# The order of x_high and x_low: by joint, or as x has it, with TensorE stepping over three joints

## What was changed

x_high and x_low now lie in the order of x: for each time step, the three joints of the chunk, in place of for each joint its 128 time steps. ScalarE and GpSimd thus read x in runs of three neighbours (the next run starts 68 bytes after the last one) and write in the same order. TensorE reads the moving operand as `c v t`: the elements of one joint lie 12 bytes apart (8 in the chunk of two joints). The result in PSUM has the same order as before, and all that follows is unchanged.

```diff
         def by_joint(r, k):
             v0, vs = VCH[k]
-            return xb[r][:, :, :].rearrange("c b (t v) -> c b v t", v=V)[:, :, v0:v0 + vs, :]
+            return xb[r][:, :, :].rearrange("c b (t v) -> c b t v", v=V)[:, :, :, v0:v0 + vs]
 
         def chunk(buf, k):
             vs = VCH[k][1]
-            return buf[:, :, 0:vs * T].rearrange("c b (v t) -> c b v t", t=T)
+            return buf[:, :, 0:vs * T].rearrange("c b (t v) -> c b t v", v=vs)
...
+                def of_joints(buf, kb):
+
+                    return buf[:, kb, 0:w].rearrange("c (t v) -> c v t", t=T)
+
                 for kb in range(CB):
-                    ins = three(ps_s[q % 2][:, 0:w], (rwh[:, kb, cols], rwl[:, kb, cols]),
-                                (xh[k % 2][:, kb, 0:w], xl[k % 2][:, kb, 0:w]), kb == 0, kb == CB - 1)
+                    ins = three(ps_s[q % 2][:, 0:w].rearrange("c (v t) -> c v t", t=T),
+                                (rwh[:, kb, cols], rwl[:, kb, cols]),
+                                (of_joints(xh[k % 2], kb), of_joints(xl[k % 2], kb)), kb == 0, kb == CB - 1)
                 ins.then_inc(s1_full[q % 2], 1)
```

## What the kernel has to compute

```python
def _conv1x1(w, b, x):
    return jnp.einsum('oc,nctv->notv', w, x) + b[:, None, None]

xm = x.mean(axis=2)
def subset(Ai, c1w, c1b, c2w, c2b, c3w, c3b, rw, rb):
    inp = _conv1x1(rw, rb, x)                       # 256 -> 256 channels, 48 x 128 x 17 points
    x1 = jnp.einsum('rc,ncv->nrv', c1w, xm) + c1b[:, None]
    x2 = jnp.einsum('rc,ncv->nrv', c2w, xm) + c2b[:, None]
    m = jnp.tanh(x1[:, :, :, None] - x2[:, :, None, :])
    Af = jnp.einsum('or,nruv->nouv', c3w, m) + c3b[:, None, None]
    Af = Af * alpha[0] + Ai[None, None]
    return jnp.einsum('ncuv,nctv->nctu', Af, inp)
y = jax.vmap(subset)(A, ...).sum(0)
y = jax.nn.relu(gbn_s[:, None, None] * y + gbn_b[:, None, None] + x)
# then two dilated temporal convolutions, a max pool and a 1x1 branch on y, each from a 1x1
# convolution; concatenated, + x, relu
```

## The kernel as it stood

| | before |
|---|---|
| median of 3 runs | 4017.53 us (4014.05 to 4019.68) |
| the profiled execution | 4024.8 us, span 4023.0 us |
| TensorE matmul (PE) busy | 3683.4 us, 92% |
| VectorE (DVE) busy | 3066.7 us, 76% |
| ScalarE (ACT) busy | 2567.3 us, 64% |
| GpSimd (POOL) busy | 1463.7 us, 36% |
| mean granted clock of TensorE | 0.961 |

### One profiled run, no edit

The page is one execution under the profiler, slowest core; times in us unless marked ns, Lnnn a source line. Parts: engine busy times, 40 slices in busy tenths (PEclk is TensorE's granted clock), DMA queues, the critical chain, the costliest instruction groups (busy, mean ns, idle before and its releaser), DMA issues.

```text
span 4023.0 us, 114014 instructions
## 1 busy us (share of the span) xinstructions
PE 3683.4 (92%) x45792; PEld 3345.7 (83%) x45792; DVE 3066.7 (76%) x5020; ACT 2567.3 (64%) x4657; POOL 1463.7 (36%) x1012
## 2 busy tenths in 40 slices
PE   6999999899999999899989999999989999899996
PEld 5888888888888888888888888888878888888885
DVE  3677777777877777787787787777777777787787
ACT  3566666666666666666666666666666666666664
POOL 3433333334333343333333343333333433333330
PEclk9999999999999999999999999999999999999998
DMA  7787788777886788777877788778877778677873
GB/s 249 230 254 220 236 249 253 231 239 235 251 254 216 235 247 253 225 244 242 251 241 231 232 252 252 218 237 251 252 229 241 236 238 258 207 240 245 252 222 122
DMA packets 903284, 952.64 MB, mean 237 GB/s; under 512 B 19534, under 2 KB 656434, under 8 KB 890422
## 3 DMA queue, kind: packets, MB, share of 16 engines
q1 hardware_dynamic: 902710, 944.71, 75.4%
HBM read 511.70 MB, written 432.93 MB: 235 GB/s over the span
## 4 chain that ended last, share of the span: by engine, by line
issue 63%; POOL 24%; PE 9%; DVE 3%; ACT 1%; POOLq 1%; DMA 1%; DVEq 0%; SPq 0%; ACTq 0%
POOL x_sum L392 13%; POOL x_low L379 7%; POOL h_low L397 4%; PE ps_inp L737 2%; PE ps_inp L738 1%; PE ps_inp L739 1%; PE ps_tr L788 1%; DVE z L643 1%; PE ps_tr L773 1%; DMA inpT<-inp_by_row 1%; PE ps_c L737 0%; DVE z L651 0%; PE ps_c L738 0%; PE ps_c L739 0%; PE ps_m L737 0%
## 5 line engine op out<-in xcount | busy, mean ns | idle before, releaser
L737 PE MATMUL ps_inp<-x_high,rw_high 128*128 128x384 f32 (+1 forms) x3456 | 1221.0, 353 | 275.9 <-POOL x_low L379 248.8
L379 POOL TENSOR_TENSOR x_low<-x,x_high 128x768 fp32r<-128x768 f32 (+1 forms) x288 | 625.9, 2173 | 1806.3 <-ACT x_high L425 1806.3
L738 PE MATMUL ps_inp<-x_low,rw_high 128*128 128x384 f32 (+1 forms) x3456 | 1158.2, 335 | 0.0
L739 PE MATMUL ps_inp<-x_high,rw_low 128*128 128x384 f32 (+1 forms) x3456 | 1156.5, 335 | 0.0
L434 ACT ACTIVATE inp<-ps_inp,derived 128x384 f32<-128x384 f32 (+1 forms) x1104 | 612.0, 559 | 740.4 <-PE ps_inp L739 735.5
L737 PEld LDWEIGHTS ps_inp<-x_high,rw_high 128*128 128x128 f32 x3456 | 671.1, 194 | 368.6 <-issue 291.5
L738 PEld LDWEIGHTS ps_inp<-x_low,rw_high 128*128 128x128 f32 x3456 | 673.9, 195 | 0.0
L739 PEld LDWEIGHTS ps_inp<-x_high,rw_low 128*128 128x128 f32 x3456 | 670.3, 194 | 0.0
L479 ACT ACTIVATE h<-ps_h,derived 64x136 f32<-64x136 f32 x1536 | 565.3, 368 | 158.4 <-PE ps_h L739 142.1
L617 DVE TENSOR_SCALAR inp<-ps_inp,derived 128x384 f32<-128x384 f32 (+1 forms) x624 | 370.7, 594 | 256.0 <-PE ps_inp L739 245.6
L631 DVE COPY yT<-ps_tr 113x512 f32<-113x512 f32 x384 | 264.2, 688 | 375.3 <-PE ps_tr L788 373.8
(11 more groups left out here) (60 smaller groups left out, 5880.2 us busy)
## 6 DMA issues: line engine op xcount, KB each, us to landing
inpT<-inp_by_row SPq DMA_DIRECT2D x384, 1024.0 KB, 8.3
inp_by_row<-inp SPq DMA_DIRECT2D x480, 576.0 KB, 4.8
x<-in_x SPq DMA_DIRECT2D x96, 1088.0 KB, 8.0
out<-x SPq DMA_DIRECT2D x96, 748.0 KB, 5.8
inp_by_row<-inp SPq DMA_DIRECT2D x96, 384.0 KB, 4.2
out<-x SPq DMA_DIRECT2D x48, 680.0 KB, 5.8
inp_by_row<-yT SPq DMA_DIRECT2D x6, 832.0 KB, 8.6
inpT<-in_rw SPq DMA_DIRECT2D x1, 768.0 KB, 4.0
```

The source lines that it names most:

```text
L379: nc.gpsimd.tensor_tensor(chunk(xl[k % 2], k), by_joint(r, k), chunk(xh[k % 2], k).bitcast(F32), ALU.subtract).then_inc(xl_ready, 1)
L737: nc.tensor.matmul(out, w[0], a[0], start=first, stop=False)
L738: nc.tensor.matmul(out, w[0], a[1], start=False, stop=False)
L739: return nc.tensor.matmul(out, w[1], a[0], start=False, stop=last)
```

## Measured

| | before | after |
|---|---|---|
| median | 4018.61 us (4 runs, 4014.05 to 4024.29) | 5344.67 us (4 runs, 5343.14 to 5345.81) |
| span of the profiled execution | 4023.0 us | 5343.4 us |
| TensorE matmul busy | 3683.4 us | 5183.7 us |
| span less that busy time | 339.6 us | 159.7 us |
| ScalarE busy | 2567.3 us | 2451.6 us |

A forecast was written before the change was run, and what follows sets the result against it. TensorE, busy 92% of the span, was taken to bound the kernel; 0.62 + 0.14 = 0.76 us x 48 samples = 36 us off gave 3980 us if the matmuls keep their pace, range 3930 to 4800 us.

The forecast's parts named there:

- The step that failed: First convolution on TensorE: matmuls of 384 columns keep their pace of 0.173 us each despite the stepped read.
- The strongest case for the other side: TensorE's moving operand read every 12 bytes streams at 1.5 times 0.173 us, adding about 850 us; chance four in ten.
- The gain that was forecast: Turn of each sample, first chunk: x_high 0.62 us and x_low 0.14 us shorter, 0.76 us x 48 samples = 36 us.
- the rate of h_low: GpSimd's contiguous h_low, 2.65 ns per element; x_low at that rate takes 2.04 us, 0.14 less.
- the clock gives those 15 us: TensorE right after the wait: a shorter wait may shorten the stretch of 0.52 us matmuls, gaining a little more, unsized.

## Review

### Why the prediction of a gain was wrong

**The step that failed.** The forecast was 3980 us, on the condition that the matmuls keep their pace when TensorE reads every third element of x_high and x_low in place of neighbours. They do not. A matmul of 384 columns with a step of 12 bytes takes 0.34 us to the next one instead of 0.173, and one of 256 columns with a step of 8 bytes 0.23 us instead of 0.118. TensorE, busy 92% of the span before, had no room for it. This is the main cause of 4018.6 to 5344.7 us: with TensorE's step alone put into the kernel before, the kernel took 5394.97 us, and with the step alone taken out of the changed kernel it took 3965.25 us.

**The sum.** The convolution has 8640 matmuls of 384 columns and 1728 of 256; 8640 x (0.340 - 0.173) us + 1728 x (0.228 - 0.118) us = 1633 us. The measured busy time of TensorE rose by 1500 us. Taken from start to start over the whole execution, idle time left out, the matmuls of 384 columns went from 1678 to 3021 us and those of 256 from 231 to 408 us, 1519 us together, and the other matmuls took some 20 us less. So before the change not all matmuls had the pace of 0.173 us: the mean was 0.194. In part this is the stretch right behind the wait of each sample, where even neighbours took 0.32 us: the granted clock was 0.50 there, the lower of its two levels (1.2 against 2.4 GHz). How much of the difference each kind of slower matmul makes was not worked out. Less idle time takes another 180 us off: 1500 - 180 = 1320 us, the difference of the two profiled spans (5343.4 - 4023.0).

**The strongest case for the other side was the right one, but mis-sized.** It put the pace of the stepped read at 1.5 times and the time at about 4830 us, with a chance of four in ten; the factor is 1.97, and the measured time lay above the whole range. The range ended at 4800 us, below even the 4830 us of that case. The factor was picked, not read from a row: before the change every moving operand on TensorE was a row of neighbours, so nothing in that profile bounded it from above. With a factor of two, the same sum would have given 4018 - 36 + 8640 x 0.173 + 1728 x 0.115 = about 5675 us, above the measured time; but that factor is known only from the result. Where a likely term has no row to size it, the range has to stay open far beyond the guess.

**The gain that was forecast is real.** With the order of x_high and x_low alone changed, the kernel took 3965.25 us against 4018.39 (ratio 0.9866, interval 0.9849 to 0.9882): 53 us less, where 36 were forecast. x_high is ScalarE's rounded copy of a chunk of x, and x_low is what GpSimd finds as x - x_high. Over all chunks of three joints they took, before:

```profile
L379 POOL TENSOR_TENSOR x_low<-x,x_high 128x768 fp32r<-128x768 f32 x240 | 551.7, 2299 | 1517.4 <-ACT x_high L425 1517.4
L425 ACT ACTIVATE x_high<-x 128x768 fp32r<-128x768 f32 x240 | 378.3, 1576 | 17.3 <-DVE derived L593 13.0 <-DMA x<-in_x 2.5
```

With the new order these means were 1997 and 997 ns. For the first chunk of a sample, the only pair that TensorE waits for, x_high fell from 1.55 to 0.98 us (0.57 less, 0.62 forecast) and x_low from 2.18 to 1.92 (0.26 less; 0.14 was forecast from the rate of h_low, an instruction of fewer elements): 0.83 us x 48 = 40 us. In the profiled executions TensorE's idle time fell by 43.5 us (339.6 to 296.1; 38 of them are waits for x_low), and its busy time by 15 us, with a granted clock of 0.968 instead of 0.961. That the clock gives those 15 us, as the forecast held possible, fits but was not tested apart. In the changed kernel even less of the wait is left (121.1 us): x_high and x_low run on beside the matmuls before them, which now take longer.

**The clock does not explain the loss, and it tells something about the limit.** The stretches right after the wait, in the kernel before and in the changed kernel (columns: stretch, its length in us, busy time of PE, PEld, DVE, ACT and POOL with counts, granted clock, DMA share, GB/s):

```profile
2027.00:2030.00 3.00, 2.99 (x11) 3.00 (x11) 2.96 (x6) 0.58 (x1) 0.98 (x1) 0.50 0.02 5
```

```profile
2058.00:2061.00 3.00, 2.63 (x8) 2.46 (x9) 2.90 (x6) 0.19 (x1) 0.91 (x2) 0.50 0.48 135
```

Both are at a granted clock of 0.50, after TensorE had been idle for 4.50 and 1.89 us. In the first, the matmuls of 384 neighbours follow each other at 0.32 us instead of 0.173:

```profile
2027.81 0.52 PE L739 MATMUL ps_inp<-x_high,rw_low 128*128 128x384 f32 x1
2028.13 0.52 PE L737 MATMUL ps_inp<-x_high,rw_high 128*128 128x384 f32 x1
```

In the second, the stepped matmuls follow each other at 2059.22 - 2058.88 = 0.34 us, the same as at the full clock, while the matmuls on y, which read neighbours, take 0.22 us instead of 0.13. Over all 48 samples, the first unit (six matmuls) behind the wait has a mean pace of 0.311 us before the change and 0.341 after it, the later chunks 0.174 and 0.340. So at both levels of the clock the stepped read goes at about 384 / 0.34 = 1130 elements per us and partition, and TensorE's granted clock does not set that pace. What does was not shown.

**Two neighbours and four.** With a step of 8 bytes, and with runs of two elements and a gap of two, the matmuls use two elements of each 16 bytes, and both ran at half rate here (0.340 and 0.347 us for 384 columns), while runs of four ran at 0.177 us. The Trainium skill, page "SBUF — State Buffer", section "Specifications (TRN2)", gives lines of 16 bytes in SBUF and asks for at least two hits for each line for the full bandwidth. The size of 16 bytes agrees with the runs of four; the two hits do not, and for TensorE's moving operand in fp32r the measurement decides: two were not enough, four were.

**The step on GpSimd.** x_low, whose reads of x went from a step of 68 bytes to runs of three neighbours, went from 2299 to 1997 ns, a factor of 1.15 between the two. The Trainium skill, page "GPSIMD Engine Reference", section "7. Performance pitfalls for Q7 kernels", gives about half as much again for each element in kernels written for GpSimd's cores that read with a step of over 8 bytes; x_low is a built-in instruction with one stepped input of two, and it shows the same direction and less of it.

### What to carry to other kernels

Before a permutation is moved from the engine that writes a tile into the access pattern with which TensorE reads it, count the neighbours that the pattern takes at a time: for an fp32r moving operand, one or two at a time nearly halved the rate, whatever the step from 8 to 64 bytes (three were not tried), and runs of four or more with gaps cost nothing that mattered (0.177 against 0.173 us). On an engine with spare time (ScalarE, 64% busy) the same permutation cost 0.58 us for each chunk, most of it beside TensorE; on the engine that bounds the kernel it cost 0.17 us for each of 36 matmuls, about 6 us for each chunk. Split such a change in two and time the parts: here a gain of 1.3% was hidden in a loss of 33%.

### What the hardware showed that was not expected

- The cost of a stepped moving operand has nearly one size. Steps of 8, 12, 16, 32 and 64 bytes paced at 0.340, 0.340, 0.347, 0.327 and 0.327 us for 384 columns, against 0.173 for neighbours; the widest steps were the least slow.
- Two neighbours at a time are worth nothing (0.347 us), four are worth all (0.177 us).
- The stepped matmul kept its 0.34 us when the granted clock fell to 0.50, where a matmul on neighbours of y went from 0.13 to 0.22 us.
- ScalarE's copy of 768 elements fell from 1576 to 997 ns when its reads went from a step of 68 bytes to runs of three neighbours.
